# A four-layer transformer on one core: new instruction orders, pipeline stages and banks, and set-up loads issued later

**Trace summary.** The page is one execution under the profiler, slowest core; times in us unless marked ns, Lnnn a source line. Parts: engine busy times, 40 slices in busy tenths (PEclk is TensorE's granted clock), DMA queues, the critical chain, the costliest instruction groups (busy, mean ns, idle before and its releaser), DMA issues.

```text
span 620.2 us, 19974 instructions
## 1 busy us (share of the span) xinstructions
PE 539.7 (87%) x6464; PEld 376.4 (61%) x6464; DVE 470.8 (76%) x1478; ACT 459.1 (74%) x1127; POOL 392.7 (63%) x1100
## 2 busy tenths in 40 slices
PE   7548669999998989989999899999989988888886
PEld 2214447777666666666766666666666656666665
DVE  3546567777998999989887787888889988877431
ACT  1126358888888888888888778778798878887653
POOL 4234353566766777676666645566888899977432
PEclk8757689999999999999999999999999999999989
DMA  8967465776566445886556646845655364243200
GB/s 249 298 160 170 118 117 114 185 158 153 111 120 108 108 92 110 184 170 127 128 119 113 121 100 116 162 118 122 129 128 128 73 93 72 55 77 66 57 11 30
DMA packets 162555, 75.50 MB, mean 122 GB/s; under 512 B 138634, under 2 KB 160266, under 8 KB 162454
## 3 DMA queue, kind: packets, MB, share of 16 engines
q1 hardware_dynamic: 160630, 72.04, 54.6%
q10 hardware_dynamic: 1824, 2.19, 1.1%
HBM read 38.47 MB, written 1.40 MB: 64 GB/s over the span
## 4 chain that ended last, share of the span: by engine, by line
PE 36%; DVE 23%; DMA 15%; issue 10%; POOL 9%; ACT 5%; DVEq 0%; SPq 0%; ACTq 0%; POOLq 0%
DMA qkT<-stack 12%; DVE mx L1274 12%; PE bank L696 7%; PE bank L788 4%; PE bank L642 4%; PE bank L766 4%; PE bank L656 3%; PE bank L732 2%; ACT e L930 2%; PE bank L798 1%; PE bank L679 1%; PE bank L733 1%; ACT L966 1%; ACT stack L908 1%; POOL qy L1528 1%
## 5 line engine op out<-in xcount | busy, mean ns | idle before, releaser
L1274 DVE TENSOR_REDUCE mx<-bank 128x4 f32<-128x512 f32 x256 | 162.4, 681 | 15.5 <-PE bank L656 14.3
L930 ACT ACTIVATE e<-bank 128x512 f32<-128x512 f32 x256 | 136.0, 595 | 38.6 <-PE bank L679 37.2
L1537 POOL TENSOR_TENSOR stack<-rem,stack 128x144 bf16<-128x144 f32 x128 | 57.1, 458 | 78.9 <-ACT stack L916 75.9
L766 PE MATMUL bank<-h2A,wa 128*128 128x256 f32 x256 | 80.0, 401 | 1.5 <-ACT h2A L956 1.5
L788 PE MATMUL bank<-w,gT 128*128 128x144 f32 x512 | 81.1, 295 | 0.0
L696 PE MATMUL bank<-e,v 128*32 128x128 f32 x2048 | 72.6, 284 | 1.3 <-DVE mx L1274 0.2
L642 PE MATMUL bank<-wa,hA 128*128 128x432 f32 x128 | 68.3, 617 | 2.9 <-DVE rem L1173 1.6
L788 PEld LDWEIGHTS bank<-w,gT 128*128 128x128 f32 x512 | 68.5, 191 | 2.5
L696 PEld LDWEIGHTS bank<-e,v 128*32 128x32 f32 x2048 | 55.2, 113 | 14.0 <-issue 13.7
L656 PE MATMUL bank<-qkT 60*128 60x128 bf16 x1024 | 46.6, 222 | 15.6 <-DMA qkT<-stack 14.3
L656 PEld LDWEIGHTS bank<-qkT 60*128 60x128 bf16 x1024 | 31.8, 96 | 46.4 <-issue 25.3
(11 more groups left out here) (150 smaller groups left out, 1358.5 us busy)
## 6 DMA issues: line engine op xcount, KB each, us to landing
mod<-mod_scratch SPq DMA_DIRECT2D x60, 432.0 KB, 4.6
wa<-in_wcat SPq DMA_DIRECT2D x4, 576.0 KB, 4.9
qkT<-mT SPq DMA_DIRECT2D x128, 6.0 KB
ws_raw<-in_wlast SPq DMA_DIRECT2D x4, 445.5 KB
mod<-in_wcat SPq DMA_DIRECT2D x4, 432.0 KB, 6.2
mod<-mod_scratch ACTq DMA_DIRECT2D x4, 432.0 KB, 5.8
w<-in_w2cat SPq DMA_DIRECT2D x4, 360.0 KB, 7.1
out_x<-x SPq DMA_DIRECT2D x8, 144.0 KB, 1.9
```

The lines of the kernel that those rows point to most:

```text
L766: pe.matmul(dst, wa[:, w, cols], h2A[:, par, :], start=True, stop=False)
L930: act.activation(e[:, par, g * GRP:(g + 1) * GRP, :], bank[K_BANK[par][g]][:], ACT.Exp, scale=float(D) ** -0.5).then_inc(e_rdy[g], 1)
L1274: dve.tensor_reduce(mx[:, par, g * GRP:(g + 1) * GRP], bank[S_BANK[par][g]][:].rearrange("p (h k) -> p h k", k=T), AX_X, ALU.max).then_inc ...
L1537: pool.tensor_tensor(slots[:, of, k, 0:D], heads(rem[:, par, :])[:, of, :], slots[:, of, 3, 0:D], ALU.subtract).then_inc((x3q_rdy, x3k_rdy ...
```

**Starting point.**

- time, median of 3: 622.23 us (622.11 to 624.83)
- profiled execution: 622.07 us, span 620.2 us
- TensorE matmul busy: 539.7 us (87%)
- VectorE busy: 470.8 us (76%)
- ScalarE busy: 459.1 us (74%)
- GpSimd busy: 392.7 us (63%)
- share of the chain that ended last: TensorE 36%, VectorE 23%, DMA 15%, issue 10%, GpSimd 9%, ScalarE 5%

**Task.**

```python
mod = silu(c) @ W_ada + b_ada                       # per sequence: 6 x 144
sh1, sc1, g1, sh2, sc2, g2 = split(mod, 6)          # layer 1: tanh on the gates
h = norm(x) * (1 + sc1) + sh1
q, k, v = split(h @ W_qkv + b_qkv)                  # 16 heads of 9
q, k = norm_per_head(q), norm_per_head(k)           # layers 1 and 3 only
o = softmax(q @ k.T * 9 ** -0.5) @ v
x = x + g1 * (o @ W_proj + b_proj)
h = norm(x) * (1 + sc2) + sh2
x = x + g2 * (gelu(h @ W_fc1 + b_fc1) @ W_fc2 + b_fc2)   # 144 -> 576 -> 144
```

**Patch.** The loops get one period more, `NP + 8`. In all five engine loops the calls stand in a new order. The offsets of most calls grow by one period (two batches); `modulate1` and a few more on VectorE are moved by half a period against the rest, so that pair t's first modulation stands at the end of period t. Several products change banks, with new `after` lists. On SyncE the modulation loads of layer 0, the query-key gains and layer 1's weights, which were issued from period 0 on, are issued from period 2 on, and the three weight transfers are spread over three periods. The splits of the next layers' weights start one period later. No operation is added, removed or resized.

The diff, cut: the `after` lists that are left out change in the same manner, and the loops of ScalarE, GpSimd and the rest of VectorE's are reordered in the same manner.

```diff
-WS_AT = (0, 2, 11, 19)
-WA_AT = 23
-HT_BANK = 3, 6
+WS_AT = (0, 3, 12, 20)
+WA_AT = 24
+HT_BANK = 6, 1
 QKV_BANK = 0, 1
-MT_BANK = 7, 4
-AV_BANK = 1, 6
+MT_BANK = 2, 1
+AV_BANK = 7, 3
 OB_BANK = 7, 3
 OT_BANK = 4, 3
-PJ_BANK = 6, 6
-S_BANK = (2, 6, 4, 3), (3, 5, 7, 6)
-K_BANK = (6, 7, 4, 3), (2, 4, 3, 5)
+PJ_BANK = 7, 2
+S_BANK = (2, 6, 4, 5), (3, 5, 7, 6)
+K_BANK = (3, 7, 4, 6), (6, 4, 3, 5)
 W_FIRST = 0
-T2_BANK = 7
+T2_BANK = 5
 W_BANK = (2, 5)
...
+        def load_w_part(eng, l, part):
+            to, of = ((wa[:, l % 2, :], wcat[l, 0:P, 0:WCOLS]), (wb[:, l % 2, :], wproj[l]), (w2[:, l % 2], w2cat[l]))[part]
+            eng.dma_start(to, of).then_inc(ld_w[l % 2], 16)
+
         def load_w(eng, l):
-            eng.dma_start(wa[:, l % 2, :], wcat[l, 0:P, 0:WCOLS]).then_inc(ld_w[l % 2], 16)
-            eng.dma_start(wb[:, l % 2, :], wproj[l]).then_inc(ld_w[l % 2], 16)
-            eng.dma_start(w2[:, l % 2], w2cat[l]).then_inc(ld_w[l % 2], 16)
+            for part in range(3):
+                load_w_part(eng, l, part)
 
...
             def first_loads(t):
 
-                if t < PAIRS // 2:
-                    load_mod(sp, 0, 0, PAIRS // 2 + t)
-                if t < PAIRS:
-                    load_mod(sp, 0, 1, t)
                 if t == 0:
                     next_ws(1)
-                elif t == 1:
+                elif t == 3:
+                    sp.wait_ge(mod_out[1], 32 * (L - 1))
+                elif t == 5:
                     sp.dma_start(qk_g[:], qkaff[:, 0, :].partition_broadcast(P)).then_inc(ld_qk, 16)
                     sp.dma_start(qk_b[:], qkaff[1, 1, :].partition_broadcast(P)).then_inc(ld_qk, 16)
-                elif t == 2:
-                    load_w(sp, 1)
-                elif t == 3:
-                    sp.wait_ge(mod_out[1], 32 * (L - 1))
+                if 2 <= t < 2 + PAIRS // 2:
+                    load_mod(sp, 0, 0, PAIRS // 2 + t - 2)
+                if 2 <= t < 2 + PAIRS:
+                    load_mod(sp, 0, 1, t - 2)
+                if 4 <= t < 7:
+                    load_w_part(sp, 1, t - 4)
 
...
-            for t in range(NP + 10):
-                stack_rows(2 * t - 3)
-                next_mod1(t - 4)
-                maxima_rows(2 * t - 4)
-                next_mod2(t - 6)
-                stack_rows(2 * t - 2)
-                maxima_rows(2 * t - 3)
+            for t in range(NP + 11):
+                next_mod2(t - 8)
+                stack_rows(2 * t - 5)
+                maxima_rows(2 * t - 6)
+                next_mod1(t - 5)
+                stack_rows(2 * t - 4)
+                maxima_rows(2 * t - 5)
                 first_loads(t)
                 next_weights(t - 7)
                 if t in (WS_AT[1] + 3, WS_AT[2] + 3):
                     next_ws(2 if t == WS_AT[1] + 3 else 3)
-                result(t - 7)
+                result(t - 8)
             sp.wait_ge(out_done, 16 * PAIRS)
 
 
@@ -493,123 +496,122 @@
...
             def s01_after(b):
                 if b % 2 == 0:
-                    after((w_read, b // 2 - 4), (f2_read, b // 2 - 4), (f0_read, b // 2 - 4), (k0_read, b - 3),
-                          (s0_read, b - 2))
-                    after((pj_read, b - 3), (hT_read, b + 3), (k0_read, b - 2), (s3_read, b - 1),
-                          (pj_read, b - 4), (av_read, b - 3), (s1_read, b - 2))
-                else:
-                    after((ob_read, b - 2), (hT_read, b + 3), (k2_read, b - 2), (s3_read, b - 1),
-                          (oT_read, b - 4), (k3_read, b - 3), (s0_read, b - 2))
-                    after((k3_read, b - 2), (wB_read, b // 2 - 4), (s1_read, b - 2))
+                    after((w_read, b // 2 - 4), (f2_read, b // 2 - 4), (f0_read, b // 2 - 4), (mT_read, b - 2),
+                          (pj_read, b - 5), (s0_read, b - 2))
+                    after((k3_read, b - 2), (s3_read, b - 1), (hT_read, b + 2), (k0_read, b - 3),
+                          (s1_read, b - 2))
+                else:
+                    after((ob_read, b - 2), (av_read, b - 2), (k2_read, b - 2), (oT_read, b - 4),
+                          (k0_read, b - 3), (s0_read, b - 2))
+                    after((T2_read, b // 2 - 3), (k3_read, b - 2), (s3_read, b - 1), (wB_read, b // 2 - 4),
...
             def av_after(b):
                 if b % 2 == 0:
-                    after((qkv_read, b + 3), (av_read, b - 2))
-                else:
-                    after((s1_read, b + 1), (pj_read, b - 2), (hT_read, b + 4), (k0_read, b - 1), (s3_read, b),
-                          (pj_read, b - 3), (av_read, b - 2))
+                    after((k1_read, b), (s2_read, b + 1), (pj_read, b - 2), (ob_read, b - 2), (av_read, b - 2))
+                else:
+                    after((k2_read, b), (oT_read, b - 2), (k0_read, b - 1), (s0_read, b), (ob_read, b - 2),
+                          (av_read, b - 2))
...
+            for t in range(NP + 8):
+                values(2 * t - 8, 0)
+                values(2 * t - 8, 1)
+                query_scores(2 * t - 6, 1)
+                query_scores(2 * t - 6, 0)
+                qkv_mm(2 * t - 3)
+                key_scores(2 * t - 7, 0)
+                key_scores(2 * t - 7, 1)
+                ob(2 * t - 8)
+                proj(2 * t - 9)
+                h2T(t - 6)
+                hT(2 * t - 2)
+                oT_tr(2 * t - 8)
+                mT_tr(2 * t - 6)
+                values(2 * t - 7, 0)
+                values(2 * t - 7, 1)
+                proj(2 * t - 8)
+                fc1(t - 6, 0)
+                ob(2 * t - 7)
+                fc1(t - 6, 2)
+                fc1(t - 6, 1)
+                query_scores(2 * t - 5, 1)
+                query_scores(2 * t - 5, 0)
+                fc1(t - 6, 3)
+                qkv_mm(2 * t - 2)
+                fc1(t - 6, 4)
+                key_scores(2 * t - 6, 1)
+                key_scores(2 * t - 6, 0)
+                fc2(t - 6, 0, (0, 1))
+                fc2(t - 6, 1, (0, 1))
+                fc2(t - 6, 0, (2, 3))
+                mT_tr(2 * t - 5)
+                fc2(t - 6, 1, (2, 3))
+                oT_tr(2 * t - 7)
+                hT(2 * t - 1)
                 fc2_last(t - 6)
-                query_scores(2 * t - 4, 1)
-                qkv_mm(2 * t - 1)
-                query_scores(2 * t - 4, 0)
-                key_scores(2 * t - 5, 1)
-                ob(2 * t - 6)
-                key_scores(2 * t - 5, 0)
-                hT(2 * t)
-                h2T(t - 5)
-                oT_tr(2 * t - 6)
-                values(2 * t - 5, 0)
-                values(2 * t - 5, 1)
-                fc1(t - 5, 0)
-                mT_tr(2 * t - 4)
-                fc1(t - 5, 2)
-                ob(2 * t - 5)
-                proj(2 * t - 6)
-                fc1(t - 5, 1)
-                fc1(t - 5, 3)
-                query_scores(2 * t - 3, 1)
-                query_scores(2 * t - 3, 0)
-                fc1(t - 5, 4)
-                qkv_mm(2 * t)
-                fc2(t - 5, 0, (0, 1))
-                key_scores(2 * t - 4, 1)
-                key_scores(2 * t - 4, 0)
-                fc2(t - 5, 1, (0, 1))
-                fc2(t - 5, 0, (2, 3))
-                mT_tr(2 * t - 3)
-                fc2(t - 5, 1, (2, 3))
-                hT(2 * t + 1)
-                oT_tr(2 * t - 5)
...
-                if t == 4:
+                if t == 7:
...
+            for t in range(NP + 8):
+                modulate2_2(t - 6, 1)
+                gate2(t - 7)
+                modulate1(2 * t - 1)
+                square_sums(2 * t - 4)
+                modulate2(2 * t - 2)
+                modulate2(2 * t - 1)
+                maxima(2 * t - 6, 2)
+                maxima(2 * t - 6, 1)
+                maxima(2 * t - 6, 3)
+                maxima(2 * t - 6, 0)
...
+                moments1(t - 8, 1)
+                remainder(2 * t - 3)
+                variance1(t - 8)
+                stats2(2 * t - 8)
+                first_slots(2 * t - 3)
+                modulate2_1(t - 5, 0)
+                add2(t - 7)
+                modulate2_2(t - 5, 0)
                 modulate1(2 * t)
-                modulate2_2(t - 5, 0)
-                modulate1(2 * t + 1)
-                modulate2(2 * t)
-                stats2(2 * t - 8)
-                modulate2(2 * t + 1)
-                square_sums(2 * t - 2)
-                modulate2_2(t - 5, 1)
-                gate(2 * t - 7)
-                gate2(t - 6)
-                maxima(2 * t - 4, 3)
-                maxima(2 * t - 4, 2)
-                maxima(2 * t - 4, 0)
-                square_sums(2 * t - 1)
-                sums(2 * t - 6)
-                guard(t - 1)
-                divided(2 * t - 6)
-                halve_exponent(t - 1)
-                maxima(2 * t - 4, 1)
-                guess(t - 1)
-                newton(t - 1, 0)
-                moments2(2 * t - 8)
-                newton(t - 1, 1)
-                newton(t - 1, 2)
-                moments1(t - 7, 1)
-                halley(t - 1, 0)
```

(235 more changed lines are left out.)

84 lines of the change are left out of this document (1 added, 83 removed).

**Estimate beforehand.** The prediction took TensorE to set the pace in the steady stretch, so a new order wins its idle time: 6 us there plus 5 us in the fill make 11 us, 622 to 611 us, between 599 and 625.

**Effect.** New time over old: 0.9862, so faster.

The changed kernel took 615.42 us (median of 4, 614.41 to 617.15), the kernel before 623.53 us (median of 4 with those of the same session); the ratio is 0.9862, 95% interval 0.9822 to 0.9902: 1.4% faster, some 8 us (8.1 by the medians, 8.6 by the ratio). The profiled execution took 617.15 us, span 615.4 us.

What follows compares the result with a forecast made beforehand.

Steps and rivals of the forecast that it cites:

- Step 1: TensorE, 140 to 560 us: a third of 18.6 us of waits (h transpose, scores, maxima transpose) goes, 6 us.
- Step 2: Fill: first two transposing loads, 6.72 and 8.58 us, both back at 4.3 would save 6.7 us; counted as 5.
- Step 3: Loops' extra period: holds little more than the first modulation, so its length should not show.
- The way to the other side: VectorE's statistics, root and modulation in one period: 12 us of stall over 24 periods, giving 629 us; slower 0.20.

**Why the prediction was right in direction and near in total, and wrong in its fill and in how the waits add up.**

**The main cause.** The new orders with their banks made the kernel faster; the moved loads were the smaller part. With the orders new and the loads put back the kernel took 0.9895 of the time before (0.9845 to 0.9945), which is 6.6 us (3.4 to 9.7); with the loads moved in the old orders it took 0.9966 (0.9940 to 0.9991), 2.1 us (0.6 to 3.8). Together that is 8.7 us, and the change measured 0.9862, 8.6 us of 623.5. Orders and banks were not separated from each other. Their gain falls almost wholly on the later half. Measured from the start of one pair's transpose of h2 to that of another's, from pair 13 to pair 31 of 32 the two traces show 294.0 us before and 286.4 us after, and before that nothing is won from them. It falls there in the other profiles too: 286.1 us with the new orders and the old loads, 293.4 us the other way round. Some 1.5 us of these differences are a fall of the granted clock, which lay in the drain before the change and behind pair 31 after it; to the end of the program the two traces differ by 6.0 us (304.9 and 298.9).

**Step 1: TensorE's idle time is what an order can win; a third of three waits, 6 us.** The size held (6.6 us), but that is luck in part, as the reading behind it held only in part. The largest of the three, the transpose of h waiting for exponentials (6.7 us between 140 and 560 us), went to zero, and the transpose of the maxima fell from 5.6 to 2.1 us. But the scores' wait for the qkT loads rose from 6.3 to 11.9 us, and a wait that the prediction did not have, the key scores on the maxima that free their bank, rose from 2.1 to 7.8 us. Waits of an engine in program order are not a sum from which shares can be struck off: what is taken away ahead of one call is met again ahead of a later one if the data for that call come no sooner.

Nor was idle time all that was won. From pair 13 to 21 TensorE's idle time fell only from 9.6 to 9.2 us, but its busy time fell from 126.2 to 123.3 us, with 1603 matmuls in both. The prediction had put busy time at nothing, as no operation was added or taken away. From pair 21 to 28 the prediction's reading fits better: the idle time fell from 14.8 to 11.5 us, and the busy time rose from 108.7 to 109.9 us. Of the 5.4 us of both stretches, 3.7 are idle and 1.7 busy time. One call's place accounts for 1.6 us of the first stretch's busy time: with one q, k, v product moved back to where it stood in the old order, the changed kernel had 124.9 us there, though it lost only 0.8 us of time by it.

Two runs show what the wait ahead of h was worth. In the old orders, moving the transpose of h behind two other calls emptied its wait and won nothing (1.0010, 0.9987 to 1.0033): the transpose of h2 then waited 11.1 us, where it was 1.2 us. In the new orders, putting the wait back (7.0 us of it) cost about half of the gain (0.9934, 0.9904 to 0.9963, against 0.9862, each to the kernel before in its own session): pairs 13 to 21 took 135.6 us, against 132.5 in the changed kernel and 135.8 before. So the missing wait ahead of h is a needed part of the gain, worth 3.1 us in that stretch, and only together with the rest of the orders.

**Where it pays.** In that stretch TensorE is busy 123 of 132 us and VectorE 109, and 3.6 us of stall put back there made it 3.1 us longer: a stall of TensorE moves the end. But TensorE does not set the pace alone, and less so after the change: its share of the chain that ended last went from 36% to 19%, VectorE's from 23% to 32% and the DMA's from 15% to 19%. From pair 1 to 13, where VectorE works on the norms of q and k (140.5 of 150 us busy between 150 and 300 us), the same wait is gone too, and the time is 205.1 us against 203.2. The gain of layer 3's attention, pairs 21 to 28 (123.5 to 121.4 us), belongs to the new orders: 120.7 to 121.4 us in five profiles with them, 123.5 to 124.0 us in three with the old. It does not hang on the wait of h (121.0 us with that put back); which of the calls brings it was not isolated. Of the drain's 2.2 us (34.7 to 32.5) only some 0.8 us belong to the orders: with the old ones and no fall of the granted clock it took 33.3 us, in the run with the transpose of h moved.

**Step 2: the first two transposing loads of the fill back at 4.3 us, 5 us won.** This is the term that was mis-sized: 2.1 us in the old orders (0.6 to 3.8). The two loads did get shorter, though not down to 4.3: from 6.72 to 5.17 us and from 8.58 to 5.9 us, 4.2 us together. Yet two later ones rose from 5.5 to 8.89 us and from 4.3 to 7.57 us, 6.7 us together. The loads that left the first periods stand ahead of the transposes of the next ones. When they were moved on once more, the h2 transpose of the second pair started 2.5 us sooner (108.9 us) and that of the fifth 4.4 us later (164.7 us). The Trainium skill, DMA: Bandwidth & Descriptors, section "Issuing engines are not separate DMA queues", says that all DMAs end on the same 16 engines and interleave there, whichever engine issues them. All runs here kept these loads on SyncE's queue, so none of them tests it.

**Step 3: the extra period should not show.** It does, a little. The first transpose of h starts at 27.66 us instead of 24.97; in the other profiles it starts at 27.3 to 28.6 us with the new orders and at 25.6 and 26.3 us with the old. In the changed chain the second half of the first modulation stands behind the first statistics on VectorE (0.86 and 0.39 us) and a root on GpSimd (1.01 us), as it moved into the next period.

**The way to the other side did not come.** A pair's statistics, its root and the modulation that uses them do fall in one period now, but VectorE's waits on those roots between 140 and 560 us are 1.2 us in the trace after (0.7 + 0.5) and were 3.4 us before (2.6 + 0.8).

**What to carry to other kernels.**

Where an engine runs a fixed order, a wait in the profile is worth its size only where that engine sets the pace and the data of the calls behind it are ready; compare the same work in the two traces, stage by stage, rather than add up waits. Compare busy time, idle time and granted clock of each stage apart: here 2.9 of the 3.3 us won from pair 13 to 21 were busy time, and 1.4 of the 2.2 us in the drain were the clock. Put a wait back into the new kernel as well as taking it out of the old one: here the first cost 0.7% (0.9934 against 0.9862) and the second won nothing. Loads moved out of one busy part of a queue come due in another, so look at what stands behind them there before counting the time won; and the orders of several engines that were made together may not bear some of them being put back (with ScalarE's and GpSimd's back the kernel took 703.65 us).

**What the runs showed of the hardware.**

TensorE's busy time changed with the same instructions. From pair 13 to 21 the profile counts 1603 matmuls before and after, and 126.2 and 123.3 us of busy time at full granted clock. The Trainium skill, Perfetto Trace Analysis, section "Identifying the Most-Contended Engine", says that matmul busy time is a poor measure of how close a kernel is to its limit, since matmuls are pipelined. These rows agree so far: the same matmuls count 2.9 us less. One piece of it is the fp32 half of the q, k, v product, on the chain of waits before and after:

```profile
422.64 0.92 PE bank L642 x2
```

```profile
420.83 0.73 PE bank L644 x2
```

Behind a 64-row chunk of fc1 it takes 0.92 us, behind a 256-column one 0.73 us. With this one call of the changed kernel moved back behind the 64-row chunk it took 0.92 us again, and pairs 13 to 21 took 0.8 us longer.
